# A two-layer routed feed-forward kernel: expert weights split into two parts once, kept in HBM, and loaded in both layers

### What does this kernel compute?

```python
def ffn(x, router_w, rg, ru, rd, sg, su, sd):        # 8 experts, top 2, 4096 rows of 128
    ...
    xg = xf[dispatch]                                # 640 rows for each expert
    gate = silu(einsum('ech,ehi->eci', xg, rg))      # rg, ru: (8, 128, 512)
    up = einsum('ech,ehi->eci', xg, ru)
    eout = einsum('eci,eih->ech', gate * up, rd)     # rd: (8, 512, 128)
    ...
    shared = silu(x @ sg) * (x @ su) @ sd            # sg, su: (128, 1024)
    return shared + routed

x = x + 0.5 * ffn(layernorm(x), ...)
x = x + attention(layernorm(x), ...)
x = x + 0.5 * ffn(layernorm(x), ...)
```

### What does the change do?

In layer one each expert is split once, in units 4, 7, ..., 25 and in the order 2 to 7, 0, 1: ScalarE copies the whole high part (128x1536), VectorE subtracts the whole low part one unit later, and GpSimd stores both parts to a tensor in HBM. Experts 0 and 1 stay in the buffers for layer one; all others, and all eight in layer two, are loaded as two parts into the buffers that the expert before last has left. GpSimd no longer splits weights.

```diff
-FIRST = SEG + 2
+PARTED = (*range(2, NE), 0, 1)
+SPLIT_AT = [SEG // 2 + 3 * i for i in range(NE)]
...
+        w_dram = nc.dram_tensor("expert_parts", [NE, 2, P, 3, IR], F32, kind="Internal").ap()
...
-                        def weights(e):
+                        def raw_weights(i):
+                            e = PARTED[i]
                             u = e % 2
-                            if 2 <= e < 4:
-                                sp.wait_ge(S["w_first"], 3 * (2 * f + e - 1))
-                            elif e >= 4:
-                                sp.wait_ge(S["w_low_gu"], (NE - 2) * f + e - 3)
-                                sp.wait_ge(S["w_low_d"], (NE - 2) * f + e - 3)
+                            if i >= 2:
+                                sp.wait_ge(S["w_split"], i - 1)
...
+                        def load_parts(e):
+                            if e >= 2:
+                                sp.wait_ge(S["gu_made"], U0 + first_unit(e - 1))
+                            for p in range(2):
+                                sp.dma_start(ws[e % 2][p][:, 0:2, :].bitcast(F32), w_dram[e, p, :, 0:2, :]).then_inc(s_wgu[e % 2], 16)
+                            if e >= 2:
+                                sp.wait_ge(S["down_done"], U0 + first_unit(e - 1))
+                            for p in range(2):
+                                sp.dma_start(ws[e % 2][p][:, 2, :].bitcast(F32), w_dram[e, p, :, 2, :]).then_inc(s_wd[e % 2], 16)
...
-                            if c < 2:
-                                weights(c)
+                            if f == 0 and c in (0, 1, 4, 5, 6):
+                                raw_weights((0, 1, 4, 5, 6).index(c))
+                            if f == 1 and c < 2:
+                                load_parts(c)
...
+                            if f == 0 and z == 4:
+                                raw_weights(5)
                             sp.dma_start(r_v[z], bcast_at(zero[:], 1, TOPK * ROWS // (8 * P))).then_inc(S["zeroed"], 16)
+                        if f == 0:
+                            raw_weights(6)
+                            raw_weights(7)
...
                         for e in range(2, NE):
-                            weights(e)
...
+                            load_parts(e)
...
-                        def first_weights(e, i):
...
+                        def keep_parts(i):
+
+                            e = PARTED[i]
+                            pool.wait_ge(S["w_split"], i + 1)
+                            for p in range(2):
+                                pool.dma_start(w_dram[e, p], ws[e % 2][p][:].bitcast(F32)).then_inc(s_wkept[e % 2], 16)
...
-                        def split_low(e):
...
+                        parted = [max(LOW_POOL[0] - 1, at + 2) for at in SPLIT_AT]
+                        for n in range(LOW_POOL[0] - 1, ROUTE + SEG + 3):
+                            if n in LOW_POOL:
+                                low(n)
+                            if f == 0 and n in parted:
+                                keep_parts(parted.index(n))
...
+                        def high_weights(i):
+                            u = PARTED[i] % 2
+                            act.wait_ge(s_wraw[u], 48 * (i // 2 + 1))
+                            if i >= 2:
+                                act.wait_ge(s_wkept[u], 32 * (i // 2))
+                            act.copy(ws[u][0][:], wraw[u][:]).then_inc(S["w_high"], 1)
...
-                            if 2 <= e < NE and k in (1, 4):
-                                high_weights(e, 0 if k == 1 else 1)
+                            if f == 0 and n in SPLIT_AT:
+                                high_weights(SPLIT_AT.index(n))
...
+                        def low_weights(i):
+
+                            u = PARTED[i] % 2
+                            dve.wait_ge(S["w_high"], i + 1)
+                            dve.tensor_tensor(ws[u][1][:], wraw[u][:], ws[u][0][:], ALU.subtract).then_inc(S["w_split"], 1)
...
-                            if 2 <= e < NE and k == 6:
-                                low_weights(e)
+                            if f == 0 and n - 1 in SPLIT_AT:
+                                low_weights(SPLIT_AT.index(n - 1))
...
-                                    if e < 2:
-                                        pe.wait_ge(S["w_first"], 3 * (2 * f + e + 1))
+                                    if f == 0 and e < 2:
+                                        pe.wait_ge(S["w_split"], NE - 1 + e)
                                     else:
-                                        pe.wait_ge(S["w_low_gu"], (NE - 2) * f + e - 1)
+                                        pe.wait_ge(s_wgu[e % 2], 32 * (f * (NE // 2) + e // 2))
```

More of the change, by code:

```diff
@@ L171, in build @@
             "listed", "lists_kept", "gu_made", "silu_made", "h_made", "h_hi", "lo_by_pool", "lo_by_dve", "down_done",
-            "kept", "dt_turned", "x_added", "xg_turned", "xg_hi", "xg_lo", "w_first", "w_first_high", "w_high_gu", "w_high_d", "w_low_gu", "w_low_d",
+            "kept", "dt_turned", "x_added", "xg_turned", "xg_hi", "xg_lo", "w_high", "w_split",
             "eo_turned", "eo_made", "dve_steps", "pool_steps", "rows_measured",
@@ L182, in build @@
         s_wraw = [sem(f"expert_weights_loaded_{u}") for u in range(2)]
+        s_wkept = [sem(f"expert_parts_stored_{u}") for u in range(2)]
+        s_wgu = [sem(f"gate_up_parts_loaded_{u}") for u in range(2)]
+        s_wd = [sem(f"down_parts_loaded_{u}") for u in range(2)]
         s_xg = [sem(f"expert_rows_gathered_{e}") for e in range(NE)]
@@ L347, in _ @@
                             sp.dma_start(xn_v[:, TPB * c:TPB * (c + 1), 0:DIM], xn[:, c % XR, :, :]).then_inc(s_xns[c % XR], 16)
-                            if c < 2:
-                                weights(c)
+                            if f == 0 and c in (0, 1, 4, 5, 6):
+                                raw_weights((0, 1, 4, 5, 6).index(c))
+                            if f == 1 and c < 2:
+                                load_parts(c)
                         r_v = r_dram[f].rearrange("(z p r) d -> z p r d", z=8, p=P)
                         for z in range(8):
+                            if f == 0 and z == 4:
+                                raw_weights(5)
                             sp.dma_start(r_v[z], bcast_at(zero[:], 1, TOPK * ROWS // (8 * P))).then_inc(S["zeroed"], 16)
+                        if f == 0:
+                            raw_weights(6)
+                            raw_weights(7)
                         sp.wait_ge(S["weighted"], f + 1)
                         sp.dma_start(xn_v[:, :, DIM:ROW], wd).then_inc(S["wd_stored"], 16)
-                        for e in range(2, NE):
-                            weights(e)
[L357 to L361, removed]
+                        if f == 0:
+                            sp.wait_ge(S["cols_made"], 2)
+                            for to, what in ((wn[:, 0, :], w_qkv[0:P, :]), (wn[0:64, 1, :], w_qkv[P:QKV, :]),
+                                             (wn[64:P, 1, :], w_qkv[0:64, :]), (wn[:, 2, :], w_proj)):
+                                sp.dma_start(to, what).then_inc(S["rest_loaded"], 16)
+                            for u in range(2):
+                                sp.wait_ge(s_wkept[u], 32 * (NE // 2))
+                        for e in range(2, NE):
+                            load_parts(e)
                         for u in range(2):
@@ L443, in put_rows @@
                                 ).then_inc(s_rows[e % 2], 16)
[L445 to L448, removed]
+                        parted = [max(LOW_POOL[0] - 1, at + 2) for at in SPLIT_AT]
[4 more added lines that the diff above has]
+                                keep_parts(parted.index(n))
                         for e in range(5):
                             gather_rows(e)
[L451 to L464, removed]
+                        for e in range(NE):
                             put_rows(e)
+                            if e + 5 < NE:
+                                gather_rows(e + 5)
                         if f == 0:
@@ L1028, in down @@
                                 w = [w[:, 2, t * P:(t + 1) * P] for w in ws[e % 2]]
-                                if k == 0 and e >= 2:
-                                    pe.wait_ge(S["w_low_d"], (NE - 2) * f + e - 1)
+                                if k == 0 and (f == 1 or e >= 2):
+                                    pe.wait_ge(s_wd[e % 2], 32 * (f * (NE // 2) + e // 2))
                                 if t == 0 and half == 0:
```

### What does the profiler show before the change?

One profiled execution on the slowest core, in us unless ns is written; L12 is line 12 of the kernel. 1 busy time (PEld: TensorE's weight loads), 2 busy tenths in 40 slices (PEclk: granted clock), 3 DMA queues, 4 the chain that ended last, 5 costly groups with the idle time before them and its releaser, 6 DMA issues. The chain is left out here.

```text
span 997.0 us, 16138 instructions
## 1 busy us (share of the span) xinstructions
PE 899.8 (90%) x5419; PEld 658.3 (66%) x5419; DVE 697.3 (70%) x1997; ACT 575.0 (58%) x973; POOL 484.1 (49%) x573
## 2 busy tenths in 40 slices
PE   2999999999974798999999989899699999999998
PEld 2677579889843565655565555555366767988985
DVE  5446977888687677767677777775244586788867
ACT  3554246667534468676767767665546523676652
POOL 2371048887415445454646465523236303778750
PEclk9999999999995799999999999999999999999999
DMA  8152211331150000000000000000123320232118
GB/s 247 33 153 54 64 34 45 105 105 39 56 143 1 1 2 2 2 2 2 1 2 2 1 2 2 1 3 1 29 90 92 110 69 17 53 101 88 54 35 255
DMA packets 79889, 52.31 MB, mean 52 GB/s; under 512 B 13632, under 2 KB 72768, under 8 KB 79808
## 3 DMA queue, kind: packets, MB, share of 16 engines
q1 hardware_dynamic: 73216, 39.35, 13.6%
q0 software_dynamic: 5120, 10.82, 3.9%
q10 hardware_dynamic: 1472, 1.12, 0.4%
HBM read 30.82 MB, written 20.19 MB: 51 GB/s over the span
## 5 line engine op out<-in xcount | busy, mean ns | idle before, releaser
L1497 DVE CUSTOM_DVE_ANT_0 a_unread<-ps,a_causal 128x128 bf16<-128x128 f32 (+3 forms) x512 | 231.4, 488 | 94.9 <-PE ps L1592 92.4
L521 ACT ACTIVATE silu<-ps 128x512 f32<-128x512 f32 (+1 forms) x256 | 132.6, 518 | 237.3 <-PE ps L1020 237.0
L833 DVE TENSOR_TENSOR h<-ps,silu 128x512 f32<-128x512 f32 (+1 forms) x256 | 150.7, 589 | 143.3 <-ACT silu L521 138.2
L1439 ACT ACTIVATE a_pm<-ps 128x1024 f32<-128x1024 f32 x160 | 164.1, 1025 | 53.7 <-PE ps L1611 51.4
L1592 PE MATMUL ps<-a_kt,a_qt 128*128 128x128 f32 (+3 forms) x512 | 162.8, 378 | 10.9 <-DVE a_negm L1497 7.6
L1364 POOL TENSOR_SCALAR_AFFINE_SELECT a_pm<-a_pm 128x512 f32<-128x512 f32 (+1 forms) x160 | 89.3, 566 | 133.3 <-ACT a_pm L1439 133.3
L420 POOL DMA_INDIRECT first<-xn_rows,gidx x80 | 87.9, 1099 | 132.5 <-DVE gidx L791 109.3
L1592 PEld LDWEIGHTS ps<-a_kt,a_qt 128*128 128x128 f32 x512 | 87.0, 196 | 85.8 <-DVE a_negm L1497 61.9
L1611 PE MATMUL ps<-a_qt,a_kt 128*128 128x128 f32 (+3 forms) x512 | 113.8, 334 | 3.1 <-DMA a_qt<-a_nmt 3.1
L840 DVE TENSOR_TENSOR h_lo<-h,h_hi 128x320 fp32r<-128x320 f32 (+1 forms) x162 | 109.5, 676 | 0.0
L440 POOL DMA_INDIRECT routed_rows<-second,sidx x80 | 81.5, 1018 | 39.0 <-issue 22.5
(11 more groups left out here) (254 smaller groups left out, 1768.3 us busy)
## 6 DMA issues: line engine op xcount, KB each, us to landing
routed_rows<-zero SPq DMA_DIRECT2D x16, 512.0 KB, 5.6
first<-routed_rows SPq DMA_DIRECT2D x20, 256.0 KB, 5.2
xn_rows<-xn SPq DMA_DIRECT2D x16, 256.0 KB, 2.4
wraw<-rg SPq DMA_DIRECT2D x16, 256.0 KB, 3.2
wraw<-ru SPq DMA_DIRECT2D x16, 256.0 KB, 3.5
wraw<-rd SPq DMA_DIRECT2D x16, 256.0 KB, 4.2
wraw<-routed_rows SPq DMA_DIRECT2D x12, 256.0 KB, 4.5
x<-x_in SPq DMA_DIRECT2D x4, 512.0 KB, 9.6
```

Source lines behind the costliest of these rows:

```text
L521: act.activation(s_[:, n % 2, 0:width(n)], ps[:, 2 * (n % 2), 0:width(n)], ACT.Silu).then_inc(S["silu_made"], 1)
L833: dve.tensor_tensor(h_[:, n % SPLITS, 0:w], ps[:, 2 * (n % 2) + 1, 0:w], s_[:, n % 2, 0:w], ALU.mult)\
L1439: act.activation(pm[q % 2][:, c, :], ps[:, bank:bank + 2, :].rearrange("p b c -> p (b c)"), ACT.Exp, scale=SC).then_inc(A["exp_made"], 1)
L1497: last = dve.tensor_tensor_reduce(out=unread[:, m % 2, part], in0=ps[:, BX + m % 2, part], in1=causal[:, SEQ - keys:SEQ], scale=-1.0, scal ...
```

### How fast was the old version?

| | before |
|---|---|
| median of three runs | 997.51 us |
| profiled execution, its own time | 998.73 us |
| its span in the profile | 997.0 us |
| TensorE matmuls (PE) busy | 899.8 us, 90% |
| VectorE (DVE) busy | 697.3 us, 70% |
| ScalarE (ACT) busy | 575.0 us, 58% |
| GpSimd (POOL) busy | 484.1 us, 49% |
| HBM read, written | 30.82 MB, 20.19 MB |
| granted TensorE clock, 40 to 300 us | 0.96 to 1.00 of full speed |

### What was expected?

TensorE was taken to bound both feed-forward layers, busy for 90% of the span. A gain of 5 to 6 us less a charge of 2 to 4 us gave net 3 us less, 994.5 us; range 988.5 to 1001.

### Did it help?

Change in run time: +0.39%.

The changed kernel takes 1003.06 us (median of five runs, 1001.88 to 1004.74) against 997.91 us of the kernel before in the same session: a ratio of 1.0039, 95% interval 1.0028 to 1.0050. It is slower, by about 5 us. The profiled execution took 1004.74 us, with a span of 1003.0 us.

A forecast was written before the change was run, and what follows sets the result against it.

The forecast's parts named there:

- a gain of 5 to 6 us in the routed stages: Routed stages, both layers: TensorE's waits for low parts of expert weights sum to 5.4 us; most come back, with smaller ones.
- I charge 2 to 4 us for both: Layer one, units 19 to 25: cost of low-part splits on busy VectorE plus ScalarE's copy waiting for stores, holding up silu.
- priced a store by its own bytes at the full rate (4.5 us): Layer one: each 1.5 MB store at 347 GB/s takes 4.5 us, about two units; ScalarE's next copy into that buffer waits.
- The way to the other side: Layer one: stores crowd with zeroing stores and raw loads, ScalarE waits some 3 us at three or four splits; slower 0.3.
- 2 us at most for a low part: Layer one, units 4 to 25: VectorE's 1536-wide low part takes about three times 0.69 us; hidden up to unit 18.
- The loads of parts, priced at nothing: Loads of expert parts: double the bytes, but asked for about one expert ahead, so given no cost.

### Why was the prediction wrong?

The forecast was 994.5 us, 3 us faster, as a gain of 5 to 6 us in the routed stages less 2 to 4 us in layer one. The kernel became 5 us slower, 1003.06 us, above the range of 988.5 to 1001. Both terms had the right sign, and both were far too small: the gain was 15 us, and the loss before layer one's routed stage 19.5. The two errors pull opposite ways, so the total missed by less than either term did; that is luck.

**The main cause.** Layer one reached its routed stage 19.5 us later than before (169.9 against 150.4 us). ScalarE waited 16.7 us, three times, for raw expert weights that it was to copy; silu stands behind that copy on ScalarE, and TensorE ran dry behind silu (waits of 2.5 and 6.9 us for h, and one of 5.5 us where there had been 1.7). Two of the three loads were late because they followed zeroing stores (4 MB in all) in the same queue, at a time when these and the new stores of parts kept the transfers full at 357 to 370 GB/s from 70 to 105 us. With the zeroing stores moved behind the loads, and nothing else changed, the kernel took 992.9 us, a ratio of 0.9937 to the kernel before instead of 1.0039; with the parts of six of the eight experts not stored and the zeroing stores in place it took 992.68 us (0.9932). Either of the two, taken away, brings the routed stage of layer one forward by 12 us, to 157.4 and 157.7 us. Moving the zeroing stores also takes 4 MB out of the full stretch, so these runs do not say what the order of the queue alone is worth.

**The step that failed: "I charge 2 to 4 us for both".** This was its price for the split work and the new stores in layer one. The prediction priced a store by its own bytes at the full rate (4.5 us) and took the wait for that store to be what holds ScalarE. In the changed kernel no wait of ScalarE ended with a store; its 16.7 us were for raw loads. What counted was the sum of all that wanted the transfers in those 35 us, and the order in the queue: zeroing stores that nothing needed yet went ahead of loads with a reader waiting. The fifth low part was done at 82.1 us, which freed a buffer; the queue was issuing zeroing stores until 92.2, and the load landed at 104. With the zeroing stores moved behind, that load landed 4.6 us after its buffer was free instead of 21.9, and the routed stage was as short as in the changed kernel (93.9 us).

**The way to the other side was named, with too small a price.** The prediction gave the crowding of stores, zeroing stores and raw loads as the strongest way to a slower kernel, at three or four waits of 3 us, a loss of 9 us and 1001 us. The mechanism was this one; the waits were 3.3, 4.0 and 9.4 us. Delays add up along the chain: the later each split comes, the later its store, the next load and the store of the row weights behind them (issued at 115.9 us instead of 96.4). The clock adds to it, and had no term in the prediction. After the waits TensorE's granted clock was 0.61 of full speed from 59 to 62 us, and 0.51 and 0.50 from 92 to 95 and 103 to 112 us, its lower level of 1.2 GHz, with 512-column matmuls 0.43 us apart instead of 0.23; where the kernel before had 1.00. By these rows that costs about 5 us, an estimate.

**Split work as such was not what failed.** The prediction gave VectorE 2 us at most for a low part; it took 1.75 us alone, and up to 2.85 us beside GpSimd. With the zeroing stores moved and the first late load issued 6.7 us earlier, the kernel took 988.75 us (0.9893), and 4.3 of the 19.5 us remained. The 1.48 us copy in front of silu, and a lower clock around it, probably have a part in these; the division is not shown. The loads of parts, priced at nothing, cost nothing that shows: none of TensorE's waits in either routed stage is for one.

**The gain, "5 to 6 us", was 15 us.** The routed stages went from 101.2 to 93.9 and from 101.0 to 93.3 us. The cause was the one given, GpSimd's subtractions: with them alone narrowed to a few columns in the kernel before, it took 987.3 us (0.9882), and VectorE's 320-column subtraction h_lo fell from a mean of 0.69 to 0.49 us; with ScalarE's and VectorE's own share of the splitting narrowed instead, it took 997.2 us (0.9972), and h_lo stayed at 0.67 us (the kernel before took 999.9 us beside both). The size was wrong because only those waits were summed in which TensorE's matmuls show as idle (5.4 us). Matmuls overlap, their ends are modelled, and part of the waiting had been booked as busy: PE 96.4 us of 101.5 for work that later took 93.8. The weight loads showed more of it: 92.1 us busy in a stage of 101.5 us, so 9.4 us at most to be had in layer two and 9.1 in layer one. The records of weight loads overlap as well (0.19 us long, 0.15 us apart where nothing waits), so this is a bound; 7.7 and 7.3 us came. VectorE's stretch gave the same warning: 62 subtractions at 0.2 us on average above their usual length, 12.4 us in a stage.

One of these subtractions had lasted 3.27 us, from 871.26 to 874.53 us, while GpSimd ran two of 1.31 and 1.29 us, the second ending at 874.17. VectorE was done 0.36 us after GpSimd, less than its usual 0.47 us, and GpSimd's two took no longer than its other ones: this reads as VectorE standing until GpSimd was done, not as both running slowly. The Trainium skill says on the page SBUF — State Buffer, in SBUF: two separate sides, that a VectorE operation with two inputs in SBUF and a GpSimd operation that reads SBUF share a port pair by an exclusive lock; the one that starts first has it for its whole instruction, and the other blocks. The trace agrees on the blocking, with these numbers; which started first it does not settle, since VectorE's record begins 0.36 us before GpSimd's first.

### What carries over to other kernels?

Before traffic is added to a stretch, sum all that moves there and read the issuing queue in order: a transfer that nobody waits for yet (here zeroing stores, first needed when the first expert's rows are put back) belongs behind the loads that an engine is about to wait for. Where TensorE is the bound, read what a stage could win at most from the weight loads' busy time against its length, not from the matmuls' idle time alone. A VectorE operation on two SBUF operands whose mean is well above its minimum asks for a look at what GpSimd does at that moment.

### What did the runs show of the hardware?

Issuing is not free, and takes longer when something else fills the transfers: a 512 KB zeroing store took the queue about 1.35 us to issue in the kernel before (eight in 10.78 us) and 2.7 us beside the stores of parts in the changed one (the last four in 10.73 us); with the parts of six experts not stored it was 1.3 us (eight in 10.58 us). What stands behind in that queue waits as well: the raw load was issued at 92.25 us, 10.1 us after its buffer was free.

The transfers moved 369 GB/s from 78 to 92 us and 370 GB/s from 92 to 105 us, stores and loads together. The Trainium skill, DMA: Bandwidth & Descriptors, Specifications, gives about 358 GB/s as one core's limit to HBM; these windows lie 3% above that, and the measurement decides.
